# The last part of a conv, Mamba and expert-mixture kernel: expert outputs summed in pairs on VectorE, a 12 to 4 split with GpSimd, and a rewritten small layer norm

### Which function is being tuned?

```python
agg = jax.ops.segment_sum(msg, dst, num_segments=M).reshape(M, HEADS * NUM_EXPERTS) + b_gat
scores = _layernorm(agg, ln_gamma, ln_beta).reshape(M, HEADS, NUM_EXPERTS).mean(1)
...
topk_s, topk_i = jax.lax.top_k(scores, TOP_K)      # TOP_K = 2
w = jax.nn.softmax(topk_s, axis=-1)
out = jnp.zeros_like(x)
for ei in range(NUM_EXPERTS):                      # 4 experts
    g = jnp.where(topk_i == ei, w, 0.0).sum(-1)
    hh = jax.nn.gelu(x @ W1[ei] + b1[ei], approximate=False)
    out = out + g[..., None] * (hh @ W2[ei] + b2[ei])
```

### Which lines change?

- The combination on DVE takes nodes 0 to 11, POOL's takes 12 to 15.
- DVE sums the experts as POOL does: one add of two pairs of experts, then two adds into `t2`, in place of the tensor_reduce and one add.
- The layer norm stands written out; the mean is scaled and subtracted in one scalar_tensor_tensor; the gamma product comes before the wait for the square root, the product with the reciprocal after it.
- The scores stay a sum over the heads, and the factor 1/4 is the scale of ScalarE's exponential.

```diff
-DVE_NODES = 11
+DVE_NODES = 12
...
-            f(gate[:], gate[:], ACT.Exp).then_inc(s["ln_std"], 1)
+            f(gate[:], gate[:], ACT.Exp, scale=1.0 / HEADS).then_inc(s["ln_std"], 1)
...
-            norm(agg[:], agg[:], agg[:], atmp[:], gs[:], 10, HE, None)
+            k(v.tensor_reduce(out=gs[:, 0, :], in_=agg[:], axis=AX, op=ALU.add))
+            k(stt(out=agg[:], in0=bc(gs[:, 0, :], 2, HE), scalar=-1.0 / HE, in1=agg[:], op0=ALU.mult, op1=ALU.add))
+            k(tt(atmp[:], agg[:], agg[:], ALU.mult))
+            k(v.tensor_reduce(out=gs[:, 2, :], in_=atmp[:], axis=AX, op=ALU.add))
+            ts(gs[:, 3, :], gs[:, 2, :], 1.0 / HE, 1e-5, ALU.mult, ALU.add).then_inc(s["ln_var"], 1)
             k(tt(agg[:], agg[:], bc(rows16[:, 1, :], 1, NPO), ALU.mult))
+            v.wait_ge(s["ln_std"], 10)
+            k(v.reciprocal(gs[:, 5, :], gs[:, 4, :]))
+            k(tt(agg[:], agg[:], bc(gs[:, 5, :], 2, HE), ALU.mult))
             k(tt(agg[:], agg[:], bc(rows16[:, 2, :], 1, NPO), ALU.add))
             k(v.tensor_reduce(out=sc[:], in_=agg[:].rearrange("p j (h x) -> p j x h", h=HEADS), axis=AX, op=ALU.add))
-            k(ts(sc[:], sc[:], 1.0 / HEADS, None, ALU.mult))
...
             k(tt(ev, ev, bc(gate[:, jj].rearrange("p j e -> p (j e)"), 2, C), ALU.mult))
-            k(v.tensor_reduce(out=d_tok[:, jj], in_=eo[:, jj].rearrange("p j e c -> p j c e"), axis=AX, op=ALU.add))
-            tt(t2[:, jj], t2[:, jj], d_tok[:, jj], ALU.add).then_inc(s["out_ready"], 1)
+            k(tt(eo[:, jj, 0:2, :], eo[:, jj, 0:2, :], eo[:, jj, 2:4, :], ALU.add))
+            k(tt(t2[:, jj], t2[:, jj], eo[:, jj, 0, :], ALU.add))
+            tt(t2[:, jj], t2[:, jj], eo[:, jj, 1, :], ALU.add).then_inc(s["out_ready"], 1)
```

More of the change, by code:

```diff
@@ L1099, in conv_sum @@
                 tt(x_tok[:, i, :], x_tok[:, i, :], ps[:, 5 + i % 2, 0:C], ALU.add).then_inc(s["t1_ready"], 1)
[L1101 to L1115, removed]
             def center(sl, src):
```

### What did one profiled run look like?

The page is one execution under the profiler, slowest core; times in us unless marked ns, Lnnn a source line. Parts: engine busy times, 40 slices in busy tenths (PEclk is TensorE's granted clock), DMA queues, the critical chain, the costliest instruction groups (busy, mean ns, idle before and its releaser), DMA issues.

```text
span 724.4 us, 11004 instructions
## 1 busy us (share of the span) xinstructions
PE 536.0 (74%) x4083; PEld 340.7 (47%) x4083; DVE 610.0 (84%) x1196; ACT 300.1 (41%) x345; POOL 288.6 (40%) x179
## 2 busy tenths in 40 slices
PE   2768999999999958673977977887788687960050
PEld 2257879889888934220323322332333374740040
DVE  4999998987989698578899999899999636479987
ACT  2531332531211342867686555566556202320040
POOL 4034213202102000046666666466666405777204
PEclk8679999999999969975899999899999955555555
DMA  8300000000000010000000000000000000012300
GB/s 219 81 2 3 1 3 3 2 10 3 2 9 3 8 41 0 0 1 0 0 0 0 0 0 1 0 0 0 0 0 0 1 0 15 9 8 7 4 1 29
DMA packets 17583, 8.44 MB, mean 12 GB/s; under 512 B 14690, under 2 KB 16770, under 8 KB 17282
## 3 DMA queue, kind: packets, MB, share of 16 engines
q1 hardware_dynamic: 15746, 7.26, 3.9%
q0 software_dynamic: 1792, 0.58, 2.1%
HBM read 6.58 MB, written 1.25 MB: 11 GB/s over the span
## 4 chain that ended last, share of the span: by engine, by line
PE 41%; DVE 31%; issue 18%; ACT 8%; DMA 1%; DVEq 1%; POOL 0%; ACTq 0%; SPq 0%; POOLq 0%
DVE ps L1296 10%; PE ps L587 10%; PE ps L579 9%; PE ps L606 3%; PE ps L793 3%; PE ps L563 3%; DVE arena L1303 3%; PE ps L805 2%; PE ps L756 2%; DVE arena L1483 2%; DVE g L1485 2%; PE ps L713 2%; ACT arena L865 1%; PE ps L666 1%; DVE arena L1155 1%
## 5 line engine op out<-in xcount | busy, mean ns | idle before, releaser
L478 POOL TENSOR_TENSOR arena<-arena 128x1024 f32<-128x1024 f32 x64 | 150.6, 2355 | 83.7 <-DVE arena L1303 32.4
L1303 DVE TENSOR_TENSOR_SCAN arena<-arena,ps 128x1024 f32<-128x1024 f32 x64 | 146.3, 2286 | 10.3 <-ACT arena L950 2.1
L713 PE MATMUL ps<-arena,ident 128*128 128x512 f32 x256 | 128.0, 628 | 31.0 <-POOL arena L478 31.0
L450 POOL TENSOR_TENSOR arena<-arena 128x1280 f32<-128x1280 f32 x16 | 39.7, 2503 | 169.9 <-DVE arena L1170 143.1
L954 ACT ACTIVATE arena<-ps 128x1024 f32<-128x1024 f32 x64 | 65.5, 1023 | 75.2 <-POOL arena L478 57.0
L713 PEld LDWEIGHTS ps<-arena,ident 128*128 128x128 f32 x256 | 46.3, 196 | 94.8 <-POOL arena L478 55.7
L1296 DVE TENSOR_TENSOR ps<-arena,ps 128x1024 f32<-128x1024 f32 x64 | 77.3, 1208 | 2.1 <-PE ps L699 2.0
L950 ACT ACTIVATE arena<-arena,neg_a 128x1020 f32<-128x1020 f32 x64 | 73.2, 1144 | 10.0 <-DVE arena L1290 4.2
L865 ACT ACTIVATE arena<-ps 128x768 f32<-128x768 f32 x48 | 37.4, 810 | 94.0 <-PE ps L606 94.0
L507 POOL DMA_INDIRECT arena<-node_rows,src_idx x56 | 56.3, 1006 | 46.8 <-DMA node_rows<-hrow 30.0
L587 PE MATMUL ps<-arena 128*32 128x64 bf16 x2048 | 69.8, 319 | 2.7 <-DVE arena L1155 2.7
(11 more groups left out here) (314 smaller groups left out, 750.5 us busy)
## 6 DMA issues: line engine op xcount, KB each, us to landing
arena<-dram_edges SPq DMA_DIRECT2D x2, 1024.0 KB, 7.5
arena<-dram_x SPq DMA_DIRECT2D x2, 512.0 KB, 5.4
arena<-node_rows,src_idx POOLq DMA_INDIRECT x56, 2.6
x_tok<-dram_x SPq DMA_DIRECT2D x1, 512.0 KB, 10.1
res_scratch<-x_tok SPq DMA_DIRECT2D x4, 128.0 KB, 2.0
arena<-res_scratch SPq DMA_DIRECT2D x1, 512.0 KB, 3.3
w<-dram_w SPq DMA_DIRECT2D x3, 128.0 KB, 2.6
out<-arena SPq DMA_DIRECT2D x1, 352.0 KB, 2.2
```

Of the source, the lines that this page charges most:

```text
L478: g.tensor_tensor(gg[e], hh[e], cs[e], ALU.mult).then_inc(s["g_ready"], 1)
L713: m = pe.matmul(ps[:, 4 + q, :], ident[:], gg[e][:, 512 * q:512 * q + 512], start=False, stop=True, skip_group_check=True)
L1303: v.tensor_tensor_scan(o, x0, x1, 0.0, ALU.mult, ALU.add).then_inc(s["scan_ready"], 1)
```

### How long did it take before?

| what | value |
|---|---|
| median of 3 runs | 726.32 us |
| profiled execution's own time | 726.69 us |
| span of its trace | 724.4 us |
| busy: DVE / POOL / ACT | 610.0 / 288.6 / 300.1 us |
| granted clock of TensorE, mean | 0.84 |
| POOL, L516, 640 elements per partition | 716.12 us, lasts 1.54 |
| DVE, L1104 and L1497, the two scalings | 0.18 and 0.19 us |
| DVE, 256-element tensor_tensor (L1105 and others) | 0.42 us |
| DVE, L1277, tensor_tensor of 2048 elements | 2.29 us |
| POOL, L450, two products of 1280 elements | 4.72 us together |
| POOL, L466, beside the row of L1281 below | 306.21 us, lasts 4.73 |
| issues of the two output DMAs on SyncE (L384, L386) | 719.56 and 720.31 us |

### What happened to the run time?

Change in run time: +0.16%.

The changed kernel took 727.33 us (median of 41 runs, 726.16 to 730.44) against 726.19 us before (median of 41 runs, 724.92 to 729.14). The ratio is 1.0016 with a 95% interval of 1.0009 to 1.0024: slower by 1.1 us. Single executions of the two kernels overlap, but the interval leaves out 1, and the change is 0.16%, with 0.24% as the interval's upper end. The predicted 727.1 us was close.

The account below looks back on a forecast made before the run. The prediction took DVE's serial tail and the output DMA to set the end. Gates 0.7 us earlier, engines taking turns until 720.6 to 721.8, and up to 0.4 for DMA order gave 0.8 more: 727.1 us, range 724.2 to 728.4.

Parts of the forecast that it names:

- Taking turns: Combination after the gates: DVE's 7.0 us and POOL's 4.6 alternate, less about 0.15 per handover; last work ends 720.6 to 721.8.
- three places in the trace before: POOL's 1280-element product lasting 5.23 us, not 2.4; DVE's last add 1.24, not 0.89; a 2.29 us DVE product taking 6.04.
- 0.16 us + 1.04 ns per element: Duration of a DVE tensor_tensor running alone: 3.37 us (3072 elements), 1.76 (1536), twice 0.96 (768), 7.0 us together.
- The norm: Before the gates: gamma multiply moved into the root wait takes off 0.46 us, dropped score scale 0.2; gate ready 0.7 earlier.
- DVE sets the end: Serial tail: DVE's gates, products and sums, then the output DMA, end the kernel; DVE's last end before was 720.28.
- the DMA term: Output: POOL may end last and its DMA stands first in SyncE's order, so the second DMA leaves up to 0.4 us later.
- The strongest way to the other side: After the first product engines overlap well; POOL ends near 718.2, DVE near 717.3: 724.2 us; faster by over 0.2%: 0.23.

### Why was the prediction right, and where its sum was not?

**The main cause.** The changed kernel is 1.1 us slower because it replaced the one DVE operation that left GpSimd alone, a tensor_reduce of 5.12 us, with tensor_tensors that read two operands from SBUF. GpSimd's operations wait for those and they for GpSimd's. GpSimd's last add ends 10.64 us after the start of DVE's first product (the moment when the gates are ready) instead of 8.77, and the program ends only 4.85 us after that add, when GpSimd's queue has finished its closing DRAIN. From the first product's start to the span's end that makes 15.49 us instead of 13.64, 1.85 us more; the norm gives 0.6 us back; 1.2 us remain, and 1.14 were measured. With only the tensor_reduce put back, and the split of nodes as in the changed kernel, GpSimd's last add ended after 8.07 us and the kernel took 724.68 us, 2.6 us less than the changed one.

**Taking turns: right, and well sized.** The prediction held that the two engines take turns when both read two SBUF operands, and derived it from three places in the trace before. With GpSimd held until DVE was done, DVE's adds took 1.76, 0.96 and 0.96 us instead of 3.34, 1.90 and 1.36: the estimates from 0.16 us + 1.04 ns per element had been 1.76, 0.96 and 0.96. GpSimd's part took 1.89 + 1.26 + 0.72 + 0.72 = 4.6 us alone, as estimated; side by side the same four took 5.06 + 2.65 + 1.32 + 1.32 us. The lone durations of both engines, DVE's 3.36 us product among them, add up to 11.63 us, and the changed kernel needed 10.64: 0.14 us less at each of seven changes of turn, where the prediction had taken about 0.15. The last work ended at 720.85, inside the forecast 720.6 to 721.8. The Trainium skill, "SBUF — State Buffer", section "Who interferes with whom", says that a DVE instruction with two SBUF inputs contends with a GpSimd instruction that reads SBUF, and that a tensor_reduce never does on this chip. This case's traces agree: 1.26 us for GpSimd's add beside the reduce and alone, 2.65 beside the tensor_tensors. The same section calls the contention on the port pair that the two engines share an exclusive lock. Here too one engine waits for the whole instruction of the other, but for about 0.14 us at each change of turn.

**The norm: right.** The forecast was 0.7 us from a gamma product moved into the wait for the root (0.46) and a dropped scaling (0.2). Between the start of the reciprocal behind the root and the first product 0.68 us went (6.68 to 6.00). The reciprocal itself starts 0.07 us later after the table load's start (1.61 instead of 1.54), so 0.6 us remain. The code has two waits ahead of it in place of one; whether that is the reason no run shows. With this part alone the kernel took 725.85 us against 726.1, ratio 0.9996 (0.9983 to 1.0009), which is compatible with 0.6 us and doesn't prove it.

**Where the prediction's account failed: what sets the end.** The prediction began with "DVE sets the end: gates, products, sums, then the output DMA", took DVE's last add of the kernel before (720.28) as the mark to compare with, and added up to 0.4 us for the order of the two output DMAs. The path and the mark are wrong, and so is adding the third: the second DMA does leave 0.38 us behind the first (721.26 and 720.88), but the end doesn't hang on it. In the kernel before GpSimd's last add (719.53) already set the end, through a drain that ran until 724.2, 1.5 us after SyncE had seen the output land. The chain of waits of that kernel ended on DVE's last add and hid this; the closing rows of the queues show it. Two runs test it. With the DMAs' order reversed SyncE was done 0.7 us sooner and the time didn't move (727.59 us). With all nodes on DVE, one added GpSimd instruction of a single element, behind the last add, took the kernel from 723.93 to 725.92 us; in the traces the end came 2.3 us later, while SyncE had seen the output land as early as without it.

**Why the number came out all the same.** In part by luck. The prediction counted from DVE's last add (720.28) to the last work and then added the DMA term; with the last work as measured, 720.85, that makes 0.6 + 0.4 = 1.0 us. Counted at GpSimd, which sets the end, the last work moved from 719.53 to 720.85, 1.3 us. The mark was 0.75 us too late, and the term that doesn't reach the end gave back 0.4 of it. The path that the prediction followed also moved by nearly as much as the one that counts: SyncE had seen the output land at 722.7 before and at 723.9 after. So the time alone couldn't have told the two accounts apart. Of the forecast's sum, 0.8 us was likeliest and 1.1 was measured.

**The strongest way to the other side,** good overlap behind the first product with a time of 724.2 us, didn't come: side by side saved only 1.4 of GpSimd's 4.6 us against strictly one after the other.

### What carries over to other kernels?

Before work is split between VectorE and GpSimd, ask of each operation on both sides whether it reads two SBUF operands. If all do, here the times added up, and VectorE alone was faster: 9.26 us for all 16 nodes against 10.64 with help, 723.93 us against 727.33 for the kernel, of which more than half came from the end without GpSimd's late drain. The 724.68 us with the reduce beside GpSimd and these 723.93 us were not compared closely enough to say which is better. Where GpSimd helps, let the operations with one SBUF operand, such as a reduce, stand beside GpSimd's work, even where a form with two operands is shorter alone. And near a kernel's end look at the closing rows of every queue, not only at the chain: here GpSimd, whose drain is long, should have finished its last instruction about 2 us before the last output DMA was issued: 4.7 us of drain against 2.8 us from that issue to SyncE's end with all nodes on VectorE (an estimate from these two).

### What did the runs show of the hardware?

- GpSimd's closing drain ends 4.7 us after its last instruction, in the kernel before (last add ended at 719.53), in the changed kernel (720.85), and in the four other runs in which GpSimd took part in the combination. The span's end follows about 0.2 us later, 4.85 us after the add at 720.85. Behind the one-element instruction the drain ended about 4.9 us after it, so the time hardly depends on the work done. With all nodes on VectorE GpSimd's last instruction, a gather, ended at 676.58 and the drain 4.7 us later, 40 us before the end, where it cost nothing. What the engine does in that time no run shows.
- A change of turn between the engines overlaps by about 0.14 us: DVE's add that takes 1.76 us alone, issued at 713.60, ended at 716.94, 1.62 us after GpSimd's product had ended at 715.32.
